# Two transformer layers on one core: expert sums kept in PSUM with the token weights on the gated tile, next layer's first scores beside the last experts, first FFN unit inside the last attention step

## The chip, the cores and the metric
The kernel runs on one core of a Trainium2 chip, as one launch. The metric is the device time of that core in microseconds; lower is better. PE is TensorE, DVE VectorE, ACT ScalarE, POOL GpSimd, SP the engine that issues most DMAs.

## What is computed
1024 tokens (2 batches of 512) of width 256 pass two layers, in float32. Layer 0 has attention with rotary positions over 16 heads of 16, then a shared FFN and 16 routed experts of which each token takes 4; layer 1 has causal attention and a plain FFN of 704.

```python
x = x + attention0(layernorm(x))            # 16 heads, rope, softmax, output projection
h = layernorm(x)
w, sel = route(h)                           # sigmoid scores, 2 of 4 groups, top 4 of 16, weights sum to 2.5
out = sum(cw[:, e] * (silu(h @ g[e].T) * (h @ u[e].T)) @ d[e].T for e in range(16))
x = x + out + shared_ffn(h)
x = x + causal_attention1(layernorm(x))
x = x + ((silu(h1 @ gate_w.T * gate_s) * (h1 @ up_w.T * up_s)) @ down_w.T) * down_s    # h1 = layernorm(x)
```

## The kernel before
Every engine has its own queue, written out by hand with semaphores between them; nothing is scheduled by a program, so what stands behind a waiting instruction in a queue waits too. Numbers are split in a high and a low part (float32r), and each product is three matmuls: high by high, low by high, high by low. Three helper lines (L335, L336, L337) issue them all.

**Attention.** A layer has 8 groups, each of 4 heads of one batch (groups 0 to 7 in layer 0, 8 to 15 in layer 1). `attention_step(layer, c)` runs in 16 small steps u for c = -1 to 7. It is a pipeline over three groups: group c + 2 is projected (`project`, L335 to L337), turned (`turn`, L397) and stacked; group c + 1 gets its scores (`scores`, L462), whose row maxima DVE takes (`reduce`, L800, and L806 with the causal mask) and writes negated into the query stack (`split_max`, L818 and L820); group c gets transposed scores (`scores_t`, L472), exponentials on ACT (L1128) and the values product (`values`, L485). The first group of layer 1, number `GROUPS`, is group 8. Step c = -1 has scores of the first group alone. Beside the groups run the features: a normed half of the tokens is transposed (L341), its high part cast by ACT (L1085), its low part taken by DVE (L741). Steps 3 to 6 also project the first batch out and normalise it.

**Normalisation.** DVE takes statistics (L704, L710, L712), then `root` computes 1/sqrt by a bit estimate and three Newton steps on 128x4 elements, each instruction waiting for the one before (L719 to L726). Then DVE (L735) or POOL (L1358) normalises four tiles.

**Experts and FFN.** There are 46 units of 128 hidden features: for each batch one shared and 16 routed in layer 0 (n = 0 to 33), and 6 in layer 1 (n = 34 to 45). A unit's weights (384 KB) are loaded by SP into one of two stages, cast by ACT (`we_hi`, L1189), and POOL computes the low part (`we_lo`, L1296). PE computes gate and up (12 matmuls of 512 columns), ACT the silu (L1207), DVE the gated tile (`hidden`, L982 or L984), ACT its high part (`h_hi`, L1212), POOL its low part (`h_lo`, L1367), and PE two units later the down product (12 matmuls of 256 columns). In layer 0 DVE then adds each expert's four tiles to the residual, times the token's weight (`add_down`, L1002, L1000 for the shared unit). In layer 1 the down products of all six units of a half are summed in PSUM. `second_batch_chain(layer, k, ...)` carries the second batch's attention output through the first units: k is the unit at which a part of it is issued.

PE's order in the expert loop before:

```python
for n in range(FFN_FROM):
    gate_up(n)
    if n >= 2:
        down(n - 2)
    second_batch_chain(0, n, 6)
```

## Time and profile before

| | |
|---|---|
| runs | 574.79 us median of 3 (573.64 to 576.34) |
| profiled execution | 570.64 us, span 568.9 us, mean granted clock 0.973 |
| PE busy | 518.0 us (91%) |
| DVE, ACT, POOL busy | 377.0, 316.4, 272.7 us |
| chain that ended last | PE 69%, DVE 19%, issue 5%, ACT 4%, POOL 2% |

Busy shares are averages over stages with different limits, so the stages are read one by one. A matmul's shown duration overlaps the next one's; the spacing of starts tells what it costs. "Idle before" is time in which the engine stood still ahead of an instruction, with the instruction that released it.

### The profile page before, as it was taken

What the parts mean: (1) busy time and instruction counts of PE and PEld (TensorE: products, weight loads), DVE (VectorE), ACT (ScalarE), POOL (GpSimd) and SP (SyncE); (2) the same over time, 40 slices, a digit from 0 to 9 for tenths busy, and PEclk for the clock granted to TensorE, in tenths of its full rate; (3) what the DMA queues carried; (4) which work ended last, traced back from release to release, by engine and by line L of the source; (5) the groups of instructions that cost most, each with busy time, mean ns of one, the idle gap of its engine ahead of it and who ended that gap; (6) DMA issues with size and microseconds to landing.
All of it is one profiled execution on the core that took longest, in us unless ns stands there. A gap on an engine that the chain in (4) does not pass through costs nothing.

```text
span 568.9 us, 9561 instructions
## 1 busy us (share of the span) xinstructions
PE 518.0 (91%) x3272; PEld 390.1 (69%) x3272; DVE 377.0 (66%) x1040; ACT 316.4 (56%) x583; POOL 272.7 (48%) x287
## 2 busy tenths in 40 slices
PE   6789999999989898989999999778899997899996
PEld 6666666566534487878878988665677675458785
DVE  4787677777693559578478455977877778416442
ACT  4138678777667643455444454246767775554541
POOL 8075442432331075657956577344432312426673
PEclk9969999999999998998999999979999999899999
DMA  8200000000100022221232222100000000002212
GB/s 274 94 0 1 2 10 1 2 0 1 57 1 29 0 84 84 84 84 56 85 107 61 85 85 84 56 1 1 1 2 1 2 1 1 2 1 84 84 57 74
DMA packets 10415, 24.69 MB, mean 43 GB/s; under 512 B 1664, under 2 KB 3200, under 8 KB 10368
## 3 DMA queue, kind: packets, MB, share of 16 engines
q1 hardware_dynamic: 10368, 24.10, 13.7%
q8 instruction: 26, 0.43, 0.3%
q14 instruction: 21, 0.17, 0.1%
HBM read 23.04 MB, written 1.05 MB: 42 GB/s over the span
## 4 chain that ended last, share of the span: by engine, by line
PE 69%; DVE 19%; issue 5%; ACT 4%; POOL 2%; DMA 1%; DVEq 0%; SPq 0%; ACTq 0%
PE psum L335 12%; PE psum L337 12%; PE psum L336 12%; PE psum L462 10%; PE psum L485 8%; PE psum L472 7%; PE psum L397 5%; DVE maxes L800 2%; PE psum L341 2%; DVE masked_scores L806 2%; DVE bn_stats L704 2%; ACT probsT L1128 2%; DVE resid L1002 2%; PE psum L449 1%; DVE std L726 1%
## 5 line engine op out<-in xcount | busy, mean ns | idle before, releaser
L1128 ACT ACTIVATE probsT<-psum 128x512 f32<-128x512 f32 (+3 forms) x256 | 128.5, 520 | 75.7 <-PE psum L472 74.1
L462 PE MATMUL psum<-kT,qT 128*128 128x512 f32 (+3 forms) x256 | 107.8, 426 | 19.1 <-DVE maxes L806 8.5
L1296 POOL TENSOR_TENSOR we_lo<-stage_w,we_hi 128x768 fp32r<-128x768 f32 x46 | 85.0, 1849 | 78.5 <-ACT we_hi L1189 78.0
L800 DVE TENSOR_REDUCE maxes<-psum 128x1 f32<-128x512 f32 x128 | 86.0, 686 | 32.4 <-PE psum L462 31.2
L472 PE MATMUL psum<-qT,kT 128*128 128x512 f32 (+3 forms) x256 | 95.0, 383 | 3.5 <-ACT probsT L1128 2.6
L462 PEld LDWEIGHTS psum<-kT,qT 128*128 128x128 f32 x256 | 49.6, 194 | 56.7 <-DVE maxes L800 27.6
L806 DVE CUSTOM_DVE_ANT_0 masked_scores<-psum,causal_mask 128x128 f32<-128x128 f32 (+3 forms) x128 | 60.9, 487 | 25.5 <-PE psum L462 25.0
L335 PE MATMUL psum<-xT_hi,we_hi 128*128 128x512 f32 x184 | 75.0, 408 | 0.0
L337 PE MATMUL psum<-xT_hi,we_lo 128*128 128x512 f32 x184 | 73.6, 400 | 0.0
L336 PE MATMUL psum<-xT_lo,we_hi 128*128 128x512 f32 x184 | 73.2, 398 | 0.0
L1367 POOL TENSOR_TENSOR h_lo<-probsT,h_hi 128x512 fp32r<-128x512 f32 x46 | 59.6, 1296 | 21.8 <-ACT h_hi L1212 21.8
L472 PEld LDWEIGHTS psum<-qT,kT 128*128 128x128 f32 x256 | 48.7, 192 | 25.3 <-issue 10.3
L485 PE MATMUL psum<-probsT,v_stack 128*32 128x512 f32 (+3 forms) x512 | 59.6, 538 | 1.5 <-ACT probsT L1128 0.9
L982 DVE TENSOR_TENSOR probsT<-psum,probsT 128x512 f32<-128x512 f32 x34 | 23.5, 690 | 56.3 <-ACT probsT L1207 56.2
L335 PE MATMUL psum<-we_hi,h_hi 128*128 128x256 f32 x184 | 53.1, 288 | 7.5 <-DVE resid L1002 6.7
L1207 ACT ACTIVATE probsT<-psum 128x512 f32<-128x512 f32 x34 | 20.3, 598 | 61.1 <-PE psum L337 61.1
L1002 DVE SCALAR_TENSOR_TENSOR resid<-psum,route_c,resid 128x256 f32<-128x256 f32 x128 | 52.8, 475 | 0.1
L1102 ACT CAST kT<-psum 64x512 fp32r<-64x512 f32 x64 | 37.0, 579 | 28.2 <-PE psum L397 27.2
L336 PE MATMUL psum<-we_lo,h_hi 128*128 128x256 f32 x184 | 52.6, 286 | 0.0
L337 PE MATMUL psum<-we_hi,h_lo 128*128 128x256 f32 x184 | 52.6, 286 | 0.0
L1334 POOL TENSOR_SCALAR_AFFINE_SELECT probsT<-probsT 128x512 f32<-128x512 f32 x32 | 20.3, 636 | 60.8 <-ACT probsT L1128 60.8
L1212 ACT CAST h_hi<-probsT 128x512 fp32r<-128x512 f32 x46 | 28.6, 621 | 30.4 <-DVE probsT L982 22.8
(147 smaller groups left out, 1041.4 us busy)
## 6 DMA issues: line engine op xcount, KB each, us to landing
stage_w<-in_stream_w SPq DMA_DIRECT2D x46, 384.0 KB, 3.1
stage_qkv<-in_wqkv SPq DMA_DIRECT2D x2, 768.0 KB, 5.7
resid<-in_x SPq DMA_DIRECT2D x2, 512.0 KB, 5.3
out<-resid SPq DMA_DIRECT2D x8, 128.0 KB, 2.0
b_qkv<-in_bqkv SPq DMA_DIRECT2D x2, 384.0 KB, 5.4
stage_wo<-in_wo SPq DMA_DIRECT2D x2, 256.0 KB, 5.8
b_o<-in_bo SPq DMA_DIRECT2D x2, 128.0 KB, 5.4
rope_tables<-in_rope SPq DMA_DIRECT2D x1, 256.0 KB, 7.9
```

Source lines behind the costliest of these rows:

```text
L335: pe.matmul(dst, left[0], right[0], start=start, stop=False, skip_group_check=skip)
L336: pe.matmul(dst, left[0], right[1], start=False, stop=False, skip_group_check=skip)
L337: return pe.matmul(dst, left[1], right[0], start=False, stop=stop, skip_group_check=skip)
L462: mm = pe.matmul(PS[:, BANK_S1[u % 2], 0:keys], QT[g % 2][:, h // 2, qt * P:(qt + 1) * P], KT[g % 2][:, h, 0:keys], start=True, stop=True)
L472: mm = pe.matmul(PS[:, BANK_S2[u % 2], q0:SEQ], KT[g % 2][:, h, kt * P:(kt + 1) * P], QT[g % 2][:, h // 2, q0:SEQ], start=True, stop=True)
L485: mm = pe.matmul(PS[32 * h:32 * h + 32, BANK_O, q0:SEQ], VS[g % 2][:, kt, h, :], PT[:, (4 * kt + h) % NRING, q0:SEQ], start=(kt == 0), sto ...
L800: dve.tensor_reduce(MX[g % 2][:, h, qt:qt + 1], PS[:, BANK_S1[u % 2], 0:keys], AX.X, ALU.max).then_inc(s1_reduced, 1)
L806: dve.tensor_tensor_reduce(out=masked[:, u % 2, 0:keys], in0=PS[:, BANK_S1[u % 2], 0:keys], in1=MASK[:, SEQ - keys:SEQ], scale=1.0, scalar ...
L1002: ins = dve.scalar_tensor_tensor(X[:, tile, :], y, RC[:, half, t, e - 1:e], X[:, tile, :], ALU.mult, ALU.add)
L1128: act.activation(PT[:, u % NRING, q0:SEQ], PS[:, BANK_S2[u % 2], q0:SEQ], ACT.Exp, scale=SCALE).then_inc(exp_done, 1)
L1296: pool.tensor_tensor(WE[n % WRING][1][:, :], stage_w[n % 2][:, :], WE[n % WRING][0][:, :].bitcast(F32), ALU.subtract).then_inc(we_lo, 1)
L1367: pool.tensor_tensor(H[1][:, :], HF[n % 2], H[0][:, :].bitcast(F32), ALU.subtract).then_inc(h_lo, 1)
```

## The change
Names and lines below are those of the changed file where they carry a +.

- **Expert sums.** The down products of all 17 units of a batch stay in one PSUM sum (`down_pair`, as in layer 1); DVE adds it once (`add_sums`). The token weights are put on the gated tile by one DVE product of 128x512 per routed unit (`scale_hidden`). The weights of a batch are transposed by PE (`turn_routes`), copied by ACT, stored to DRAM, and one row per expert is loaded spread over all partitions (`route_row`), three buffers deep.
- **Next layer's scores.** Groups 8 (`GROUPS`) and 9 are projected at units 22 to 25, group 8 is turned at 26 and 27, its scores stand between the parts of units 29 to 32, its maxima are turned at 33. Step c = -1 of layer 1 is gone; its other work goes to step 0, whose features move to step 1.
- **First unit.** `gate` and `up` of unit 0 (and of layer 1's first) stand in step 7 at u = 12 and 14. There the transposed scores go over four banks in place of two. The turned output of the last group follows after the step.
- **Root.** DVE makes only the estimate; 13 small instructions on POOL (`root`) do the Newton steps. Normalisations of the first half at step 6 go from POOL to DVE.
- **Smaller moves.** The output bias is added tile by tile, one per attention step. The second output pair of the second batch goes from k = 2 to k = 3. In layer 0 its transposes go from k = 6 to 7, in layer 1 they stay at 4. At the start the first activations come in three loads and the weights from ACT's queue; the second half's statistics stand ahead of the first projections' copy.

```diff
+            def route_row(n):
+                half, e, k = half_of(n), n % MOE_UNITS - 1, routed_before(n)
+                if e == 0:
+                    sp.wait_ge(wT_taken, half + 1)
+                    load(ROWS[half], WT[:, half, :], rows_stored[half])
+                    sp.wait_ge(rows_stored[half], 16)
+                need(sp, h_scaled, k - BRING + 1)
+                load(WB[k % BRING][:, :], ROWS[half, e].partition_broadcast(P), row_in[k % BRING])
             for n in range(2, UNITS):
...
                 load(stage_w[n % 2][:, :], stream_w[weights_of(n)], stream_in[n % 2])
+                if is_routed(n - 2):
+                    route_row(n - 2)
...
-                need(pe, exp_done, 16 * g + u - 1)
+                if g % GROUPS == GROUPS - 1:
+                    pe.wait_ge(exp_done, 16 * g + max(u - 3, 0))
...
+                    if c == 7 and u == 12:
+                        gate(FFN_FROM * layer)
+                    if c == 7 and u == 14:
+                        up(FFN_FROM * layer)
...
+            def turn_routes(half):
+                pe.wait_ge(routed, half + 1)
+                if half == 0:
+                    pe.wait_ge(h_done, 1)
+                for t in range(TPB):
+                    mm = pe.transpose(PS[0:EXPERTS, BANK_ROUTES[half], t * P:(t + 1) * P], RC[:, half, t, :], ident[:, :])
+                mm.then_inc(wT_ready, 1)
...
                 if k == 0:
-                    pe.wait_ge(ctx_done, GROUPS * layer + GROUPS - 1)
-                    turn_output(GROUPS * layer + GROUPS - 1, T1)
+                    features_there(context_fill(layer, 1, 0) + 1)
+                    turn_output(GROUPS * layer + GROUPS - 1)
...
                 if k == 2:
-                    project_out(layer, 1, 0, T1)
-                    project_out(layer, 1, 1, T0)
+                    project_out(layer, 1, 0)
+                if k == 3:
+                    project_out(layer, 1, 1)
...
-            for n in range(FFN_FROM):
-                gate_up(n)
+            second_batch_chain(0, 0, 7)
+            for n in range(1, FFN_FROM):
+                gate(n)
+                if 29 <= n < 33:
+                    scores(GROUPS, 4 * (n - 29))
+                up(n)
+                if 29 <= n < 33:
+                    scores(GROUPS, 4 * (n - 29) + 1)
                 if n >= 2:
-                    down(n - 2)
-                second_batch_chain(0, n, 6)
+                    down_pair(n - 2, 0)
+                if 29 <= n < 33:
+                    scores(GROUPS, 4 * (n - 29) + 2)
...
+                if n >= 2:
+                    down_pair(n - 2, 1)
+                if n == 1:
+                    turn_routes(0)
+                second_batch_chain(0, n, 7)
...
-                if n == 22:
+                if n == 21:
                     for c in range(CH):
                         norm_to_features(2, 0, c)
...
-            def add_down(n):
+            def scale_hidden(n):
+                k = routed_before(n)
+                dve.wait_ge(row_in[k % BRING], 16 * (k // BRING + 1))
+                dve.wait_ge(h_done, n + 1)
+                dve.tensor_tensor(HF[n % 2], HF[n % 2], WB[k % BRING][:, :], ALU.mult).then_inc(h_scaled, 1)
...
+            def add_sums(half):
+                n = MOE_UNITS * (half + 1) - 1
                 for t in range(TPB):
...
+                    dve.tensor_tensor(X[:, tile, :], PS[:, BANK_Y[t // 2], t % 2 * DM:(t % 2 + 1) * DM], X[:, tile, :],
+                                      ALU.add).then_inc(y_added, 1)
...
             for n in range(FFN_FROM):
+                if 29 <= n < 33:
+                    for j in range(2):
+                        reduce(GROUPS, 4 * (n - 29) + j)
                 hidden(n)
-                if n >= 2:
-                    add_down(n - 2)
-                second_batch_chain(0, n, 4, 6)
+                if is_routed(n):
+                    scale_hidden(n)
+                second_batch_chain(0, n, 7)
...
             def hidden_hi(n):
-                act.wait_ge(h_done, n + 1)
+                if is_routed(n):
+                    act.wait_ge(h_scaled, routed_before(n) + 1)
+                else:
+                    act.wait_ge(h_done, n + 1)
...
+            def root(l, half):
+                tiles = slice(TPB * half, TPB * (half + 1))
+                var, y, f = VE[:, tiles], SD[:, tiles], NEWTON[:, tiles]
+                pool.wait_ge(estimated, 2 * l + half)
+                step(pool.tensor_scalar(var, var, -0.5, None, ALU.mult))
+                for k in range(3):
+                    step(pool.tensor_tensor(f, y, y, ALU.mult))
+                    step(pool.tensor_tensor(f, f, var, ALU.mult))
+                    step(pool.tensor_scalar(f, f, 1.5, None, ALU.add))
+                    if k < 2:
+                        step(pool.tensor_tensor(y, f, y, ALU.mult))
+                pool.tensor_tensor(RSTD[:, tiles], f, y, ALU.mult).then_inc(rstd_ready, 1)
...
             for n in range(FFN_FROM):
                 unit(n)
...
+                if n == 3:
+                    root(1, 1)
+                if n == 14:
                     split_weights(3)
...
+                if n == 19:
+                    root(2, 0)
...
             for n in range(FFN_FROM, UNITS):
                 unit(n)
+                if n == FFN_FROM + 3:
+                    root(3, 1)
```

How the change moves instructions is seen best in the queues. First DVE at units 0 to 2 of the experts. Before (hidden product, reciprocal and context of the last group, low part of the second batch's features at L741, the shared unit's four sums at L1000):

```order
L982 TENSOR_TENSOR probsT<-psum,probsT 128x512
L878 RECIPROCAL rdenom<-psum 128x16
L884 TENSOR_TENSOR normed<-psum,rdenom 128x4x64
L982 TENSOR_TENSOR probsT<-psum,probsT 128x512
L741 TENSOR_TENSOR xT_lo<-psum,xT_hi 128x512
L982 TENSOR_TENSOR probsT<-psum,probsT 128x512
L1000 TENSOR_TENSOR resid<-psum,resid 128x256 x4
L893 TENSOR_TENSOR resid<-psum,resid 128x256 x4
```

And in the changed kernel at the same place:

```order
L1117 TENSOR_TENSOR probsT<-psum,probsT 128x512
L1015 RECIPROCAL rdenom<-psum 128x16
L1021 TENSOR_TENSOR normed<-psum,rdenom 128x4x64
L1117 TENSOR_TENSOR probsT<-psum,probsT 128x512
L1128 TENSOR_TENSOR probsT<-probsT,route_row 128x512
L876 TENSOR_TENSOR xT_lo<-psum,xT_hi 128x512
L1117 TENSOR_TENSOR probsT<-psum,probsT 128x512
L1128 TENSOR_TENSOR probsT<-probsT,route_row 128x512
L1029 TENSOR_TENSOR resid<-psum,resid 128x256 x2
```

The sums are gone; the scaling of unit 1, which waits for the first row of weights, now stands ahead of the low part of the features.

Second, DVE in the second FFN, units 2 to 4 of that stage. Before (L893 adds the projected output, L723 to L726 are the Newton steps, L984 is the hidden product; the steps between are like the two shown):

```order
L893 TENSOR_TENSOR resid<-psum,resid 128x256 x4
L704 BN_STATS bn_stats<-resid 128x6 x4
L710 BN_AGGR mean_var<-bn_stats 128x2 x4
L712 TENSOR_SCALAR var_eps<-mean_var 128x4
L719 TENSOR_SCALAR minus_half_var<-var_eps 128x4
L720 TENSOR_SCALAR std<-var_eps 128x4
L721 TENSOR_SCALAR std<-std 128x4
L723 TENSOR_TENSOR newton<-std 128x4
```

In the changed kernel:

```order
L1029 TENSOR_TENSOR resid<-psum,resid 128x256 x2
L1119 SCALAR_TENSOR_TENSOR probsT<-psum,stream_scale,probsT 128x512
L1029 TENSOR_TENSOR resid<-psum,resid 128x256 x2
L839 BN_STATS bn_stats<-resid 128x6 x4
L845 BN_AGGR mean_var<-bn_stats 128x2 x4
L847 TENSOR_SCALAR var_eps<-mean_var 128x4
L853 TENSOR_SCALAR std<-var_eps 128x4
L854 TENSOR_SCALAR std<-std 128x4
L1119 SCALAR_TENSOR_TENSOR probsT<-psum,stream_scale,probsT 128x512
L865 TENSOR_SCALAR normed<-resid,mean_var,rstd 128x256 x4
```

The second pair of residual adds has moved behind the next hidden product, and the Newton steps have left; the normalisation now waits for POOL.

Third, SP's queue around the second expert load of the loop, in the changed kernel (before, it held nothing but the 44 loads of weights there):

```order
L342 DMA stage_w<-in_stream_w 128x768 x2
L342 DMA route_rows<-masked_scores 16x512
L342 DMA route_row<-route_rows 128x512
L342 DMA stage_w<-in_stream_w 128x768
L342 DMA route_row<-route_rows 128x512
```

The store of the weights to DRAM and one row load per routed expert now stand between the loads.

## Rows read from the trace of the kernel before

**Rows 1.** Windows by stage: length, busy us by engine (instructions), granted clock, DMA.
```profile
core 0: us, PE busy (x) PEld busy (x) DVE busy (x) ACT busy (x) POOL busy (x), PEclk, DMA share, GB/s
23.50:40.90 17.40, 12.96 (x60) 9.56 (x60) 15.10 (x41) 3.58 (x7) 8.40 (x13) 0.77 0.00 0
...
175.70:193.40 17.70, 14.35 (x78) 5.58 (x78) 8.67 (x46) 11.12 (x22) 0.00 (x0) 1.00 0.00 1
193.40:357.20 163.80, 156.74 (x887) 135.17 (x884) 103.81 (x261) 76.86 (x118) 108.36 (x71) 0.98 0.27 80
357.20:375.70 18.50, 12.38 (x85) 10.39 (x84) 17.35 (x70) 3.54 (x7) 7.21 (x8) 0.87 0.09 27
...
492.90:505.80 12.90, 10.93 (x72) 5.29 (x68) 2.30 (x7) 7.74 (x19) 3.06 (x5) 0.87 0.01 2
```

**Rows 2.** Timeline of PE: start, us, what, idle before and its releaser.
```profile
27.98 0.50 PE L462 MATMUL psum<-kT,qT 128*128 128x512 f32 x1 [2.45 <-DVE maxes L800]
...
220.33 0.36 PE L335 MATMUL psum<-we_hi,h_hi 128*128 128x256 f32 x1 [1.78 <-DVE resid L1002]
...
257.07 0.36 PE L335 MATMUL psum<-we_hi,h_hi 128*128 128x256 f32 x1 [2.52 <-DVE resid L1002]
...
395.76 0.54 PE L397 MATMUL psum<-ident_r,q_stack 128*128 128x128 f32 x4 [1.72 <-DVE q_stack L820]
...
412.46 0.54 PE L397 MATMUL psum<-ident_r,q_stack 128*128 128x128 f32 x4 [1.52 <-DVE q_stack L820]
...
483.52 0.80 PE L462 MATMUL psum<-kT,qT 128*128 128x512 f32 x1 [2.52 <-DVE maxes L806]
...
529.52 1.06 PE L341 MATMUL psum<-ident,normed 128*128 128x128 f32 x8 [1.38 <-DVE normed L735]
```

**Rows 3.** Windows just behind two of those waits, columns as in rows 1.
```profile
220.70:224.00 3.30, 3.30 (x15) 3.01 (x15) 3.30 (x6) 0.57 (x1) 2.53 (x2) 0.50 0.00 0
...
395.80:399.00 3.20, 3.20 (x30) 2.66 (x31) 1.89 (x8) 1.21 (x3) 0.40 (x1) 1.00 0.00 0
```

**Rows 4.** Timeline of all engines in one expert unit.
```profile
226.36 0.60 ACT L1207 ACTIVATE probsT<-psum 128x512 f32<-128x512 f32 x1 [1.08 <-PE psum L337]
...
226.86 0.83 ACT L1189 CAST we_hi<-stage_w 128x768 fp32r<-128x768 f32 x1
...
226.99 0.69 DVE L982 TENSOR_TENSOR probsT<-psum,probsT 128x512 f32<-128x512 f32 x1 [0.79 <-ACT probsT L1207]
...
227.72 0.62 ACT L1212 CAST h_hi<-probsT 128x512 fp32r<-128x512 f32 x1
227.76 1.84 POOL L1296 TENSOR_TENSOR we_lo<-stage_w,we_hi 128x768 fp32r<-128x768 f32 x1 [1.10 <-ACT we_hi L1189]
...
228.70 0.40 PE L336 MATMUL psum<-xT_lo,we_hi 128*128 128x512 f32 x1
...
228.94 0.40 PE L337 MATMUL psum<-xT_hi,we_lo 128*128 128x512 f32 x1
...
229.56 1.29 POOL L1367 TENSOR_TENSOR h_lo<-probsT,h_hi 128x512 fp32r<-128x512 f32 x1
```

**Rows 5.** Line L1008, DVE's output sum: duration ns min/median/max.
```profile
L1008 DVE TENSOR_TENSOR resid<-resid,normed x4: 411/872/1510, 544.6 to 565.5; 128x256 f32<-128x256 f32 x4
```

**Rows 6.** POOL's groups by form, 40 to 160 us: busy us, mean ns, idle before.
```profile
L1345 POOL TENSOR_TENSOR rotated<-qkv,rope_tables 128x128 f32<-128x128 f32 x24 | 10.5, 460 | 0.0
L1347 POOL TENSOR_TENSOR roped<-roped,rotated 128x256 f32<-128x256 f32 x12 | 8.8, 737 | 0.9
...
L1377 POOL TENSOR_TENSOR resid<-resid,b_o 128x1024 f32<-128x1024 f32 x2 | 4.8, 2378 | 0.0
...
L1358 POOL TENSOR_SCALAR normed<-resid,mean_var,rstd 128x256 f32<-128x256 f32 x3 | 3.6, 1222 | 0.0
```

**Rows 7.** Timeline of DVE in the second FFN, residual adds and first Newton step.
```profile
519.71 0.76 DVE L893 TENSOR_TENSOR resid<-psum,resid 128x256 f32<-128x256 f32 x2 [0.68 <-PE psum L337]
...
523.04 0.16 DVE L723 TENSOR_TENSOR newton<-std 128x4 f32<-128x4 f32 x1
```

**Rows 8.** DMA issues: operation, count, KB each, median us to landing.
```profile
out<-resid SPq DMA_DIRECT2D x8, 128.0 KB, 2.0
```

More of the change, by code:

```diff
@@ L356, in features_there, with project_out @@
                 pe.wait_ge(xT_lo_done, n)
-            def project_out(layer, half, pair, bank):
+            def project_out(layer, half, pair):
                 if pair == 0:
@@ L365, in project_out @@
                     for c in range(CH):
-                        mm = product(PS[:, bank, j * DM:(j + 1) * DM], [w[:, c, t * P:(t + 1) * P] for w in XT],
+                        mm = product(PS[:, residual_bank(half, pair), j * DM:(j + 1) * DM],
+                                     [w[:, c, t * P:(t + 1) * P] for w in XT],
                                      [w[:, c, :] for w in WO], start=(c == 0), stop=(c == CH - 1))
@@ L598, in down_sum @@
[L598 to L611 removed]
+                factor(n, gate_bank(n), 0)
@@ new lines, in up, with factor @@
+            def up(n):
+                if n in (0, FFN_FROM):
+                    pe.wait_ge(ctx_done, GROUPS * (n // FFN_FROM + 1) - 1)
+                factor(n, up_bank(n), CH * P).then_inc(gu_ready, 1)
+            def factor(n, bank, w0):
+                W, half = WE[n % WRING], half_of(n)
+                for j in range(CH):
+                    mm = product(PS[:, bank, :], [w[:, w0 + j * P:w0 + (j + 1) * P] for w in W],
+                                 [w[:, j, cols_of(half)] for w in XT], start=(j == 0), stop=(j == CH - 1))
+                return mm
@@ L613, in router_logits @@
+            def down(n):
+                for pair in range(2):
+                    down_pair(n, pair)
             def router_logits(half):
@@ L900, in second_batch_chain @@
                     context_lo(layer, 1, 1)
-                if k == 2:
-                    for pair in range(2):
-                        residual(layer, 1, pair)
-                if k == norm_at - 1:
+                if k in (2, 3):
+                    residual(layer, 1, k - 2)
+                if k == 3:
                     dve.wait_ge(resid_done, TILES * (layer + 1))
@@ L1032, in _ @@
                 norm_lo(0, 0, c)
+            dve.wait_ge(x_in[2], 16)
+            for t in tiles_of(1):
+                statistics(t)
             for unit in range(2):
@@ L1038, in _ @@
             take_qT(0, 0)
-            dve.wait_ge(x_in[1], 16)
-            for t in tiles_of(1):
-                statistics(t)
-            variances(1)
-            root(0, 1)
             for c in range(-1, GROUPS):
```

560 lines of the change are left out of this document (320 added, 240 removed).

## The prediction

> **What bounds the kernel now.** I read the stage windows first, then TensorE's own timeline for its idle pieces, then the granted clock behind those, and last the rows of one expert unit. The chip works at two levels: where TensorE is fed it is the bound, and what can be won is its idle time and the half clock that follows. In the first-expert stage it is busy 156.74 of 163.80 us, in the stage that computes group 8's scores alone 12.38 of 18.50, in the last attention step of layer 0 14.35 of 17.70 [rows 1]. The idle pieces name their causes [rows 2]: 1.78 and 2.52 us for DVE's residual sums in the experts, 1.72 and 1.52 for a small DVE write to the query stack, 2.45 and 2.52 for DVE maxima that stood behind a root, 1.38 for the normalisation in the second FFN. After the 1.78 wait the granted clock was 0.50 (1.2 GHz); after the 1.72 wait it stayed 1.00 (2.4 GHz) [rows 3]. The low stretch after 220.7 holds for 3.3 us in its window, so a wait of 1.8 us or more costs another 1.7 us.
>
> An expert unit is 12 gate and up products, 0.24 us apart [rows 4], so 2.8 us, and 12 half-width ones, about 1.4 by difference from a period near 4.3 us (an estimate: 163.8 us, less 10.4 lost and some 8 of other work, over 34). POOL already spends 1.84 + 1.29 = 3.1 us of each [rows 4].
>
> **The change, part by part: what it wins.**
> (a) The 4 residual sums per expert leave DVE, 136 in all, and 8 come back; one scaling pass of 128x512 per routed expert comes, 32 in all. TensorE no longer waits for a bank of sums. The stage's 163.80 - 156.74 = 7.1 us idle [rows 1] and two low stretches of 1.7 go: **-10.4**.
> (b) Group 8's scores move beside experts 29 to 32 and its projections before them. The 18.50 us stage keeps its 12.38 of products, which only move; 6.1 idle goes. Its clock was 0.87, so 2.4 us of full speed were missing, part of them in the idle; I take 1.8: **-7.9**.
> (c) The add of the output bias is cut from one pass of 2.38 us to four of about 0.74 (the row of 256 elements) [rows 6]. The query-stack writes stalled behind it by 1.72 and 1.52 [rows 2]; 0.74 of lock would leave little: **-2.4**.
> (d) The second half's root leaves DVE ahead of the first scores: 2.45 us of TensorE's idle [rows 2], and part of a clock of 0.77 over 17.40 us [rows 1]. DVE paces that stage, so I count only 0.6 for the clock: **-3.1** (0 to -5; the loads at the start are now split over two queues and may land later by up to a microsecond).
> (e) The last attention step gets four banks for transposed scores and 2.8 us of gate and up products. Layer 0 has 17.70 - 14.35 = 3.3 idle, of which the last exponential's wait stays: -2.2. Layer 1 has 12.90 - 10.93 = 2.0 at a clock of 0.87: -1.9. **-4.1**.
> (f) Step 6 of layer 0 loses a root on DVE but waits for one on POOL: **-1.0** (0 to -3). In layer 1 the root must follow a mask on POOL and DVE waits for it at u = 5, so the 2.52 [rows 2] stays: 0.
> Won: 10.4 + 7.9 + 2.4 + 3.1 + 4.1 + 1.0 = 28.9.
>
> **What it adds.** The root is now 13 dependent small steps on POOL. No row shows one of 4 elements. POOL's products take 0.460 us for 128 elements and 0.737 for 256, a line that meets zero elements near 0.18, and a dependent one starts 0.9/12 = 0.08 later [rows 6]: 0.27 each, **3.5 us a root** (bounds: 2.4 at 0.18 without more, 6.0 if each costs what 128 elements cost, 13 x 0.46). On DVE the same work ran at 0.20 a step.
> (g) Where experts begin, everything hangs on the first row of weights. Let s be the end of the last values product. The turned output needs ACT's copy: TensorE waits 0.7. The weights are turned at s + 4.3, copied by ACT till 5.0, stored to DRAM and loaded back, twice a transfer of some 2.0 us (an output tile of 128 KB [rows 8]; bounds 1.5 and 3): s + 9.2. DVE's scaling of unit 1 stands there in its queue, and behind it the low part of the second batch's features; ACT's cast of unit 1 waits too, with the high part behind it. So the output projection, ready to run at s + 8.9, starts near s + 11.7: 2.8 idle, then a low stretch: 0.7 + 2.8 + 1.7 = **+5.2** (1 to 8).
> (h) At experts 14 and 15 POOL also splits the next layer's weights (3.5 and 1.3 us). A scaling that meets the 3.5 us pass waits for its end, and POOL's spare time per unit falls from 4.3 - 3.1 = 1.2 to 0.5. I follow the queue to weights 2.0 late for unit 17 and 18 together: **+2.0** (0 to 5).
> (i) Root of layer 1's first norm: statistics end 4.5 us after unit 19's gate and up, POOL ends unit 19 at 5.3 and the root at 8.8; then POOL goes straight to a 1.84 us weight pass, and the four DVE normalisations start behind it and end at 12. TensorE, one unit earlier than before, wants them at 9.9: 2.1 + 1.7 = **+3.8** (0 to 6).
> (j) Units 29 to 32 give DVE four masked maxima each beside hidden and scaling; a scaling behind a weight pass makes the next score late: **+1.5** (0 to 5).
> (k) Layer 1's step 0 gets the last sums and statistics on DVE (some 4 us in a step of 17 with 4 to spare): +1.0. The root and four normalisations of 1.22 [rows 6] follow the last mask on POOL, so step 1's features and first mask come late: 17 + 3.5 + 4.9 = 25.4 against 24.5 wanted, and the mask 1.2 after that: +2.2. **+3.2** (0 to 7).
> (l) Second FFN. The second output pair moves one unit later, to k = 3, and the transposes stay at k = 4. Now: residual at 519.71, Newton's steps from 523.04 [rows 7], so 3.3 us; then 3.5 on POOL; POOL's next weight pass again takes 1.84; four normalisations 1.4: 10.1. TensorE comes for them one unit, 4.2 us, after the pair: 5.9 idle and 1.7 of low clock, less today's 1.38: **+6.2** (1.5 to 9).
> Added: 5.2 + 2.0 + 3.8 + 1.5 + 3.2 + 6.2 = 21.9.
>
> Hidden: the 2 KB rows for experts 2 to 16 arrive a unit ahead; the rows of the second batch are stored long before; the scaling itself lies between hidden and cast with 7 us between an expert's gate products and its down product. Cover gone, each such pass would cost its 0.69.
>
> **Sum**: 28.9 - 21.9 = 7.0 saved. The profiled execution took 570.64 us (span 568.9), so it would be 563.6; the median of the runs is 574.79, 4.1 above the profiled one, and the saving is taken from that: **567.8 us**.
>
> **The lock.** DVE's one product with both inputs in SBUF against POOL took 0.411 us free and 1.510 with POOL's pass running [rows 5]. The new scaling is of that kind. In a unit DVE's hidden product ends at 226.99 + 0.69 = 227.68 and would free the scaling at about 227.71; POOL's weight pass starts at 227.76 [rows 4]. By 0.05 us DVE is first, and POOL only moves back 0.6, within its spare 1.2. The Trainium skill (SBUF — State Buffer, Who interferes with whom) says that issue order decides, and that the later of the two blocks fully. By that rule a turned order would make the last rival below true, near 578 us; the trace's 1.510 agrees with the blocking.
>
> **The rivals.**
> 1. The added waits stay small: roots at 2.4 us and rows that land early leave about 8 of the 21.9: 574.8 - 28.9 + 8 = 554. For it: many of the waits are differences of a microsecond that I followed. Against: in (l) even 2.4 leaves 4.8 idle. Chance 0.17.
> 2. The bounds of the root go the other way: at 5.2 us it adds 1.7 in (i), (k) and (l), 5 together: 573, no change. For it: POOL's tensor-scalar takes 1.22 for 256 elements where its product takes 0.74 [rows 6]. Chance 0.15.
> Forecast case: 0.50.
>
> **Numbers.** A measurement of this kernel tells 0.5% from no change, 2.9 us: faster is under 571.9, slower over 577.7. The forecast's own range is 560 to 574, and 0.47 of its 0.50 lies under 571.9. Faster: 0.47 + 0.17 + 0.01 = 0.65; slower: 0.16 of rival 3 and 0.02 of the second: 0.18; the rest, 0.17, same. The range takes in most of rivals 1 and 3: 553 to 580.
>
> **What would show it.** (a, b) no idle named after residual sums; a stage from the first expert to layer 1's step 0 near 174 us, against 182 before. (g) an idle piece of 2 to 4 us before the first projection with the output weights in the experts. (i, l) transposes waiting for DVE's normalisation, 2 and 6 us, each with POOL's weight pass between root and normalisation. Lock: scaling at 0.69 in most units, POOL's pass starting 0.6 later than now. Wrong if POOL's small steps are far from 0.27, or if the scaling's mean is over 1.5.

## The result and the profile after

The changed kernel takes **607.51 us** (median of 4 runs, 604.95 to 611.31), the kernel before 574.21 (571.67 to 576.34) on the same chip: ratio **1.057, 95% interval 1.052 to 1.063**, slower by 33 us. The forecast was 567.8, in a range of 553 to 580: wrong in sign, and outside the range. The profiled execution has a span of 606.3 us against 568.9 and a mean granted clock of 0.955 against 0.973.

I cut both profiles at the same events and set the differences beside the prediction's terms. The windows of the changed kernel that carry them, columns as in [rows 1], and behind them three of the kernel before:

```profile
core 0: us, PE busy (x) PEld busy (x) DVE busy (x) ACT busy (x) POOL busy (x), PEclk, DMA share, GB/s
0.00:29.70 29.70, 21.36 (x140) 20.59 (x141) 14.12 (x35) 8.24 (x14) 13.09 (x20) 0.89 0.56 176
29.70:45.00 15.30, 12.26 (x61) 8.75 (x62) 13.83 (x29) 5.64 (x11) 8.76 (x24) 0.82 0.01 2
...
197.10:395.70 198.60, 170.89 (x955) 146.63 (x956) 125.57 (x192) 81.39 (x129) 121.34 (x103) 0.95 0.35 110
395.70:521.20 125.50, 110.76 (x814) 79.59 (x813) 87.02 (x323) 77.38 (x175) 43.32 (x89) 0.96 0.01 3
...
537.60:596.30 58.70, 50.66 (x286) 43.86 (x284) 22.01 (x41) 25.20 (x38) 35.13 (x35) 0.94 0.18 54
```
```profile
23.50:41.90 18.40, 13.96 (x62) 10.14 (x62) 15.86 (x42) 4.33 (x9) 9.40 (x14) 0.76 0.00 0
...
193.50:376.70 183.20, 170.01 (x968) 146.06 (x968) 121.83 (x330) 81.16 (x126) 116.57 (x80) 0.97 0.25 74
376.70:491.80 115.10, 105.42 (x806) 76.08 (x805) 86.94 (x318) 78.39 (x176) 39.63 (x60) 0.98 0.00 1
```

| stretch | before us | after us | difference | the prediction's terms |
|---|---|---|---|---|
| start to first scores | 23.5 | 29.7 | +6.2 | 0 (to +1) |
| first scores | 18.4 | 15.3 | -3.1 | (d) -3.1 |
| steps of layer 0 to its last scores | 132.9 | 133.0 | +0.1 | (f) -1.0 |
| to the last values product (2.8 us of gate and up moved in) | 18.7 | 19.1 | +0.4 | (e) +0.6 |
| experts, to the scores of layer 1's second group (2.8 moved out) | 183.2 | 198.6 | **+15.4** | (a, b, g to j) -8.6 |
| layer 1's steps to the last scores | 115.1 | 125.5 | **+10.4** | (c, k) +0.8 |
| to the last values product (2.8 moved in) | 14.1 | 16.4 | +2.3 | (e) +0.9 |
| second FFN to its last unit (2.8 moved out) | 52.9 | 58.7 | +5.8 | (l) +3.4 |

The terms add up to -7.0, the stretches to +37.5. Three lines miss by more than 5 us. TensorE's wins are there: inside a batch no wait is left for residual sums (one of 1.08 us stands where the second batch's sums begin, at 304.85), and the query-stack waits of 1.72 and 1.52 [rows 2] are gone from their steps. What took their place on TensorE's timeline, with the idle time before each row in brackets:

```profile
210.36 0.55 PE L398 MATMUL psum<-wo_hi,xT_hi 128*128 128x256 f32 x1 [3.54 <-ACT xT_hi L1232]
...
265.96 0.77 PE L398 MATMUL psum<-xT_hi,we_hi 128*128 128x512 f32 x1 [3.62 <-DVE probsT L1117]
...
289.59 0.79 PE L398 MATMUL psum<-xT_hi,we_hi 128*128 128x512 f32 x1 [3.46 <-POOL we_lo L1470]
...
319.63 1.97 PE L404 MATMUL psum<-ident,normed 128*128 128x128 f32 x8 [4.64 <-DVE normed L865]
...
365.27 0.30 PE L536 MATMUL psum<-kT,qT 128*128 128x128 f32 x1 [3.35 <-ACT kT L1249]
...
371.45 0.30 PE L536 MATMUL psum<-kT,qT 128*128 128x128 f32 x1 [1.09 <-DVE maxes L941]
...
565.53 1.94 PE L404 MATMUL psum<-ident,normed 128*128 128x128 f32 x8 [6.74 <-DVE normed L865]
```

The releasers differ from row to row, so the rows alone don't name one cause. Four of the seven name DVE, and the groups by form (busy, mean ns) show what became slow on it; L1128 is the new scaling, L1117 the product with the silu just ahead of it:

```profile
L1128 DVE TENSOR_TENSOR probsT<-probsT,route_row 128x512 f32<-128x512 f32 x32 | 57.4, 1795 | 7.9 <-DMA route_row<-route_rows 4.7
...
L1117 DVE TENSOR_TENSOR probsT<-psum,probsT 128x512 f32<-128x512 f32 x34 | 23.4, 689 | 47.9 <-ACT probsT L1357 47.6
```

Same shape and engine, 0.69 against 1.80 us. One expert unit of the changed kernel, all engines, rows of TensorE left out, shows why:

```profile
330.62 0.60 ACT L1357 ACTIVATE probsT<-psum 128x512 f32<-128x512 f32 x1 [1.14 <-PE psum L400]
...
331.11 0.83 ACT L1335 CAST we_hi<-stage_w 128x768 fp32r<-128x768 f32 x1
...
331.25 0.69 DVE L1117 TENSOR_TENSOR probsT<-psum,probsT 128x512 f32<-128x512 f32 x1 [1.96 <-ACT probsT L1357]
...
332.01 1.84 POOL L1470 TENSOR_TENSOR we_lo<-stage_w,we_hi 128x768 fp32r<-128x768 f32 x1 [1.17 <-ACT we_hi L1335]
...
332.04 2.36 DVE L1128 TENSOR_TENSOR probsT<-probsT,route_row 128x512 f32<-128x512 f32 x1
...
334.43 0.62 ACT L1365 CAST h_hi<-probsT 128x512 fp32r<-128x512 f32 x1 [2.50 <-DVE probsT L1128]
```

POOL's weight pass starts at 332.01, 1.39 after the silu, as before the change (1.40, [rows 4]). DVE's hidden product ends at 331.94 and the scaling starts at 332.04: **0.10 us later, where the prediction had 0.03**. So POOL is first by 0.03 us, and the scaling ends at 334.40, 0.55 after POOL's pass. Over the 32 scalings the hand-over is 0.10 each time but in two, where a row or another write was awaited; at 236.0 us DVE was first by 0.01 and took 0.69, at 274.5 it was 0.01 late and took 2.40. 19 of the 32 took over 2.1 us. The Trainium skill (SBUF — State Buffer, Who interferes with whom) says that whichever of the two is issued later waits for the whole of the other; by this row the trace agrees, and rival 3, the way named for it, came true in those 19 units, though not in every one.

### The profile page after: what moved, and what is told of

The parts are those of the page before. It is cut to its first block, busy times and chain, and to the rows that moved or that the text cites. A ratio compares the mean times of both kernels' runs of the same rounds, so it can differ in the third digit from the quotient of the medians.

```text
span 606.3 us, 9480 instructions
## 1 busy us (share of the span) xinstructions
PE 528.5 (87%) x3280; PEld 399.9 (66%) x3280; DVE 380.4 (63%) x882; ACT 316.2 (52%) x586; POOL 286.3 (47%) x382
## 3 DMA queue, kind: packets, MB, share of 16 engines
q1 hardware_dynamic: 14896, 31.50, 16.6%
## 4 chain that ended last, share of the span: by engine, by line
PE 57%; DVE 18%; issue 8%; POOL 7%; ACT 6%; DMA 3%; SPq 0%; DVEq 0%; ACTq 0%; POOLq 0%
PE psum L398 9%; PE psum L400 9%; PE psum L399 9%; PE psum L536 8%; PE psum L566 7%; PE psum L553 7%; PE psum L468 4%; DVE maxes L935 3%; DVE probsT L1128 3%; DVE normed L865 2%; PE psum L404 2%; DVE masked_scores L941 2%; DVE probsT L1117 1%; POOL we_lo L1470 1%; DMA route_row<-route_rows 1%
## 5 line engine op out<-in xcount | busy, mean ns | idle before, releaser
L1470 POOL TENSOR_TENSOR we_lo<-stage_w,we_hi 128x768 fp32r<-128x768 f32 x46 | 86.5, 1881 | 76.1 <-ACT we_hi L1335 76.0
L536 PE MATMUL psum<-kT,qT 128*128 128x512 f32 (+3 forms) x256 | 106.1, 418 | 17.5 <-DVE maxes L941 7.4
L553 PE MATMUL psum<-qT,kT 128*128 128x512 f32 (+3 forms) x256 | 93.6, 382 | 3.0 <-ACT qT L1253 1.8
L536 PEld LDWEIGHTS psum<-kT,qT 128*128 128x128 f32 x256 | 49.4, 193 | 56.9 <-DVE maxes L935 24.6
L398 PE MATMUL psum<-xT_hi,we_hi 128*128 128x512 f32 x184 | 77.6, 422 | 9.4 <-POOL we_lo L1470 5.6
L400 PE MATMUL psum<-xT_hi,we_lo 128*128 128x512 f32 x184 | 75.2, 408 | 0.0
L399 PE MATMUL psum<-xT_lo,we_hi 128*128 128x512 f32 x184 | 75.1, 408 | 0.0
L1128 DVE TENSOR_TENSOR probsT<-probsT,route_row 128x512 f32<-128x512 f32 x32 | 57.4, 1795 | 7.9 <-DMA route_row<-route_rows 4.7
L1117 DVE TENSOR_TENSOR probsT<-psum,probsT 128x512 f32<-128x512 f32 x34 | 23.4, 689 | 47.9 <-ACT probsT L1357 47.6
L398 PEld LDWEIGHTS psum<-xT_hi,we_hi 128*128 128x128 f32 x184 | 36.4, 198 | 17.3 <-POOL we_lo L1470 6.9
L1249 ACT CAST kT<-psum 64x512 fp32r<-64x512 f32 x64 | 37.0, 578 | 16.6 <-PE psum L468 15.7
## 6 DMA issues: line engine op xcount, KB each, us to landing
stage_qkv<-in_wqkv ACTq DMA_DIRECT2D x1, 576.0 KB, 7.3
```

The lines of the kernel that those rows point to most:

```text
L398: pe.matmul(dst, left[0], right[0], start=start, stop=False, skip_group_check=skip)
L399: pe.matmul(dst, left[0], right[1], start=False, stop=False, skip_group_check=skip)
L400: return pe.matmul(dst, left[1], right[0], start=False, stop=stop, skip_group_check=skip)
L536: mm = pe.matmul(PS[:, score_bank(g, u), 0:keys], QT[g % 2][:, h // 2, qt * P:(qt + 1) * P], KT[g % 2][:, h, 0:keys], start=True, stop=True)
L553: mm = pe.matmul(PS[:, score_t_bank(g, u), q0:SEQ], KT[g % 2][:, h, kt * P:(kt + 1) * P], QT[g % 2][:, h // 2, q0:SEQ], start=True, stop=True)
L1128: dve.tensor_tensor(HF[n % 2], HF[n % 2], WB[k % BRING][:, :], ALU.mult).then_inc(h_scaled, 1)
```

## The experiments

Sixteen kernels. Each is given by its edit against its base, with its median and its ratio to the kernel before, measured beside it on the same chip. That kernel's median was 573.7 to 576.0 from chip to chip, so small differences between kernels of different chips are read from stages of the profiles instead. A stretch "units a to b" runs from the start of ACT's silu of unit a to that of unit b.

### The lock: on which bank, in which order, or not at all

`e1_psum_scale` puts the weights on the up product:
```
-dve.wait_ge(h_done, n + 1)
-dve.tensor_tensor(HF[n % 2], HF[n % 2], WB[k % BRING][:, :], ALU.mult).then_inc(h_scaled, 1)
+u = PS[:, up_bank(n), :]
+dve.wait_ge(gu_ready, n + 1)
+dve.tensor_tensor(u, u, WB[k % BRING][:, :], ALU.mult).then_inc(h_scaled, 1)   # ahead of hidden(n)
```

> The token weights go on the up product in PSUM (one input in PSUM, one in SBUF) while ScalarE makes the silu; the product of two SBUF tiles is gone. Lock theory: in the changed kernel VectorE's scaling is ready 0.03 us after GpSimd's weight pass has begun and takes 2.36 us in place of 0.69 in 18 of 32 units, and the waits of TensorE that this feeds in the experts (1.51, 3.62, 3.46, 3.35 and three of 1.09 us, with their half clock) go: 15 us faster, near 592 us (586 to 598), scaling's mean 0.69. Rival, the lock is absorbed (the stretches from 281 to 289 and 295 to 304 us run at 4.2 to 4.5 us a unit in spite of it) and the time went to the start and to layer 1: 4 us or less, over 603 us.

`e2_pool_later` only turns the order:
```
+pool.wait_ge(we_hi, n + 3)
+step(pool.memset(SPARE[:, :], 0.0))     # 128x16, in routed units
 split_expert(n + 2)
```

> Only the order is turned: one small memset of 128x16 and its wait stand ahead of GpSimd's weight pass in each routed unit, some 0.2 us. Lock theory, issue order decides: VectorE is first by about 0.15 us, scaling's mean falls from 1.80 to under 0.9, GpSimd's weight pass starts some 0.7 us later than now, and most of what the first run of this set wins is won here too: 590 to 598 us. Rival (the blocking goes by something else than who comes first, or GpSimd's delay costs as much): scaling's mean stays over 1.5, or the time stays over 603 us.

`e3_no_scale` drops the scaling:

> Leaves the token weights' product out (each expert's sum is unweighted), the rows still being loaded. It bounds what the scaling costs in all, the wait for the first row of weights with it: by the lock theory 17 us faster, near 590 us, within 3 us of the run with the product in PSUM; by the rival under 5 us.

Measured: **587.65** (ratio 1.023, 1.013 to 1.033), **591.89** (1.031, 1.020 to 1.041) and **579.23** (1.009, 1.005 to 1.013). The scaling by form in e1, then a unit of e2 on DVE and on POOL:

```profile
L1128 DVE TENSOR_TENSOR psum<-psum,route_row 128x512 f32<-128x512 f32 x32 | 22.3, 696 | 52.4 <-PE psum L400 31.6 <-DMA route_row<-route_rows 20.8
```
```profile
347.53 0.69 DVE L1118 TENSOR_TENSOR probsT<-psum,probsT 128x512 f32<-128x512 f32 x1 [2.84 <-ACT probsT L1358]
348.32 0.73 DVE L1129 TENSOR_TENSOR probsT<-probsT,route_row 128x512 f32<-128x512 f32 x1
```
```profile
348.45 0.11 POOL L1555 MEMSET spare<- 128x16 f32 x1
348.64 2.13 POOL L1471 TENSOR_TENSOR we_lo<-stage_w,we_hi 128x768 fp32r<-128x768 f32 x1
```

With one input in PSUM nothing is blocked (0.696). With POOL 0.2 us later DVE is first, takes 0.73, and POOL's pass takes 2.13 in place of 1.84: now POOL is the one that waits; the scaling's mean falls to 0.88. An instruction that does nothing useful won some 15 us. The rival (blocking absorbed) falls. The waits at 289.59, 319.63, 365.27 and the 1.09s are gone in e1; the one at 265.96 is 1.03, and the one at 210.36 is 4.56 in place of 3.54. e1 changes two things at once, the bank of the operand and the place of the scaling, which now stands ahead of the product with the silu. e2 changes the order alone, so the order is shown to be worth some 15 of the 20 us; which of e1's two changes won the rest is not shown. e3 was forecast within 3 us of e1 and is 8 lower: for the most part the wait for the row, below.

`e16_seven_locked` undoes e1's edit in a kernel where seven others have cleared the added waits (base `e14_seven`, below).

> The seven edits with the one that was worth most undone: the token weights go on the hidden tile again, a product of two tiles in SBUF. Lock theory: scaling's mean is again 1.7 to 1.9 us and the kernel is 15 to 20 us slower than the seven, near 581 us. Rival: the blocking cost so much because other waits stood around it, and by itself it is hidden in the slack of a unit: under 8 us.

Measured: **585.45** (1.016, 1.010 to 1.022) against 563.20 for its base on the same chip: 22.3 us. The stretch of the experts is 190.6 us against 169.1, so all of it lies there. Scaling in it:

```profile
L1148 DVE TENSOR_TENSOR probsT<-probsT,route_row 128x512 f32<-128x512 f32 x32 | 56.5, 1767 | 6.5 <-DMA route_row<-route_rows 3.4
```

Here too the scaling goes back behind the product with the silu, so the 22.3 us are the lock and that longer way together; e2 says that most of it is the lock. It is more than I had given it.

### The start

`e4_old_loads` (base: the changed kernel) puts back x in two pieces and one queue, and ACT's first cast of the weights behind the square root (the loads are shown):
```
-act.dma_start(stage_qkv[:, :, 0:GW], wqkv[0][:, :, 0:GW]).then_inc(wfirst_in, 16)
-act.dma_start(stage_qkv[:, :, GW:], wqkv[0][:, :, GW:]).then_inc(wqkv_in, 16)
-act.dma_start(ROPE[:, :, :, :], rope).then_inc(rope_in, 16)
+load(stage_qkv[:, :, :], wqkv[0], wqkv_in)
+load(ROPE[:, :, :, :], rope, rope_in)
```

> Only the loads at the start are put back: x in two pieces, layer 0's projection weights and rope tables in one queue behind x. First scores then start near 24.5 us in place of 29.70, which is about the time before, and the kernel is 5 us faster, near 602 us (600 to 604). Rival: VectorE paces what follows and the second half's statistics, now ahead of the first scores, keep it late: 2 us or less.

Measured: **602.80** (1.049, 1.038 to 1.058), first scores at 24.4: as expected. What the split start did, DVE then POOL of the changed kernel:

```profile
8.93 0.75 DVE L839 BATCH_NORM_STATS2 bn_stats<-resid 128x6 f32<-128x256 f32 x2 [1.62 <-DMA resid<-in_x]
...
10.79 3.67 DVE L865 TENSOR_SCALAR normed<-resid,mean_var,rstd 128x256 f32<-128x256 f32 x4
```
```profile
11.66 2.65 POOL L1466 TENSOR_TENSOR wqkv_lo<-stage_qkv,wqkv_hi 128x1152 fp32r<-128x1152 f32 x1 [2.31 <-ACT wqkv_hi L1330]
```

The second piece of x lets the last statistics start at 8.93 (all four ran from 6.13 before). The normalisation then meets POOL's weight split: four of 0.41 take 3.67 us. The same lock again, on an instruction with a single tile from SBUF. That is 1.4 us of late start and 2.3 of longer normalisation (the four took 1.39 from 9.36 on before). The other 2.5 us are TensorE's clock: it waited 2.51 us for the normalised tiles, and from 18 to 22 us it was granted 0.50, where the kernel before had 1.00 and e4 has 1.00 up to its first scores.

### Queue order at the first row of weights

`e5_chain_first` (base e1): in unit 1 the features of the second batch stand ahead of the scaling on DVE, and ahead of the cast on ACT.
```
+if n == 1:
+    second_batch_chain(0, 1, 7)
 if is_routed(n): scale_up(n)
 hidden(n)
```

> On the run with the weights on the up product in PSUM (587.65 us). In unit 1 alone, VectorE takes the low part of the second batch's features, and ScalarE the high part, ahead of the scaling that stands waiting for the first row of weights. Theory: the 4.56 us in which TensorE waits there for those features, and their 1.7 us of half clock, are bought by the queue order, not by the row: the output projection runs early and the kernel is 5 us faster, near 583 us (581 to 585), and the wait moves at most to unit 1's down product. Rival: the row, which lands 11 us after the last values product, is late for the next thing too, the whole chain of units waits, and less than 2 us is won.

Measured: **579.95** (1.014, 1.008 to 1.020). The stretch from the last values product to unit 6 falls from 38.2 to 32.2 us: what the row held up was the queue behind it. The gain is as expected or a little more, and the rival falls.

### Roots, and the second FFN

`e6_root_dve` (base e1): `ON_DVE = ((1, 1), (2, 0), (3, 1))`, the same steps on DVE. `e7_ffn_early` (base e1): `if k == 3 - layer: project_out(layer, 1, 1)`, with residual, statistics and root.

> On the same base. The roots of the second batch in layer 0, of layer 1's first norm and of the second FFN go back to VectorE (about 2.0 us each in place of 3.5 on GpSimd). If GpSimd's root is what the second FFN's wait of 6.74 us is made of beside the blocked normalisation, that wait falls to 4 to 5 us and the kernel to 585 us (583.5 to 586.5). Rival: in the experts nothing waits for a root any more and VectorE's hidden products now stand behind one: no gain, 587 us or more.

> On the same base. In the second FFN the second pair of the output projection goes back to stand right behind the first, one unit (4.2 us) earlier, with its residual, its statistics and its root, which stays on GpSimd. The wait of 6.74 us falls to 2 to 3 us with the half clock behind it shorter or gone: 582.5 us (581 to 585). Rival: GpSimd's weight passes, which block the normalisation, move with it and give back half: 585 us or more.

Measured (the two kernels ran on another chip than e1): e6 **581.79** (1.017, 1.011 to 1.023), e7 **585.20** (1.022, 1.015 to 1.030). In e6 the wait of the second FFN falls from 6.74 to 5.56, less than forecast, and units 19 to 22 take 14.8 us in place of 16.6. The whole gained some 4 to 6 us, where 2.7 were expected. In e7 it falls to 4.99 only: the rival. DVE, then POOL:

```profile
537.40 4.85 DVE L865 TENSOR_SCALAR normed<-resid,mean_var,rstd 128x256 f32<-128x256 f32 x4
```
```profile
535.91 1.84 POOL L1470 TENSOR_TENSOR we_lo<-stage_w,we_hi 128x768 fp32r<-128x768 f32 x1
537.71 1.31 POOL L1556 TENSOR_TENSOR h_lo<-probsT,h_hi 128x512 fp32r<-128x512 f32 x1
538.99 1.84 POOL L1470 TENSOR_TENSOR we_lo<-stage_w,we_hi 128x768 fp32r<-128x768 f32 x1
540.80 1.31 POOL L1556 TENSOR_TENSOR h_lo<-probsT,h_hi 128x512 fp32r<-128x512 f32 x1
```

Four normalisations take 4.85 us, one for each of POOL's passes.

`e8_five` joins e1, e4, e5, e6 and e7.

> All five together: weights on the up product in PSUM, the features ahead of the scaling in unit 1, three roots on VectorE, the second FFN's pair early, and the start's loads put back. If they add up (5, 2, 5 and 4.7 us on 587.65), 571 us (567 to 575), with the kernel before at 574 to 576. What layer 1's attention lost, some 9 us, stays lost in it.

Measured: **571.33** (0.997, 0.993 to 1.001), the level of the kernel before. `e10_ffn_norm` (base e8) normalises one unit earlier: `if k == 4 - layer: normalise(...)`.

> On the same base. In the second FFN the four normalisations stand one unit earlier in VectorE's queue, right behind the root. Of the 4.89 us for which TensorE waits there, some 2 us lie between the root and the first normalisation. Theory: the wait falls to 2 to 3 us, 569 us (568 to 570.5). Rival: GpSimd's passes block the normalisations wherever they stand, no gain, over 570.5 us.

Measured: **566.26** (0.990, 0.985 to 0.994), more than forecast. The wait is 1.38, as before the change [rows 2]. DVE, then POOL, of e10:

```profile
521.18 1.71 DVE L872 SCALAR_TENSOR_TENSOR std<-newton,std 128x4 f32<-128x4 f32 x1
...
524.07 2.33 DVE L879 TENSOR_SCALAR normed<-resid,mean_var,rstd 128x256 f32<-128x256 f32 x4
```
```profile
521.02 1.84 POOL L1487 TENSOR_TENSOR we_lo<-stage_w,we_hi 128x768 fp32r<-128x768 f32 x1 [3.99 <-ACT we_hi L1355]
524.89 1.36 POOL L1573 TENSOR_TENSOR h_lo<-probsT,h_hi 128x512 fp32r<-128x512 f32 x1 [2.02 <-ACT h_hi L1382]
```

### The second batch's rows

In e8, DVE stood 7.23 us for the first row of the second batch, which the prediction called stored long before: its store stands in SyncE's queue at unit 18. `e9_rows_early` stores it at unit 14 (base e8); `e13_store_behind` behind unit 15's row (base e14); in both the four sums also stand ahead of unit 18's scaling. The first three added lines are e9's, the last three e13's (which keeps the first batch's store for n == 1):
```
+if n in (1, 14):
+    sp.wait_ge(wT_taken, n // 14 + 1)
+    load(ROWS[n // 14], WT[:, n // 14, :], rows_stored[n // 14])
 need(sp, h_scaled, k - BRING + 1)
 load(WB[k % BRING][:, :], ROWS[half, e].partition_broadcast(P), row_in[k % BRING])
+if n == 15:
+    sp.wait_ge(wT_taken, 2)
+    load(ROWS[1], WT[:, 1, :], rows_stored[1])
```

> On the run with five edits (571.33 us). The second batch's weights are stored to DRAM behind unit 14 in SyncE's queue in place of unit 18, so that the first row of that batch arrives a unit ahead like the others, and its four sums stand ahead of unit 18's scaling. There VectorE stood 7.23 us for that row and TensorE 2.94 us for the sums. Theory: both waits go, with the half clock behind them: 4 us, 567 us (565.5 to 569). Rival: the queue of units caught up behind it anyway, under 1.5 us.

> All eight edits, with the second batch's weights stored behind the row of unit 15 in SyncE's queue. With the store behind unit 14 that unit's own row stood behind the store and came late: VectorE waited 5.82 us for it. Theory: the queue order was all of it, the waits at units 14 to 16 (3.3 us of TensorE) go, those at unit 17 to 19 (2.9 us) stay away: 2 to 5 us below the seven edits of the next run, 558 to 562 us. Rival: the store reads what ScalarE and GpSimd are late with at units 14 to 16 anyway (the next layer's weights are split there), and nothing is won over the seven, within 1 us of it.

Measured: e9 **576.13** (1.005, 1.000 to 1.009), some 5 us slower than e8; e13 **562.99** (0.980, 0.976 to 0.984), equal to e14. In e9 the store waited for the turned weights till 261.41, and unit 14's own row behind it; SyncE's queue, then DVE:

```profile
261.41 0.32 SPq L343 DMA_DIRECT2D route_rows<-masked_scores  x1
261.77 0.42 SPq L343 DMA_DIRECT2D route_row<-route_rows  x1
```
```profile
266.08 0.70 DVE L1145 TENSOR_TENSOR psum<-psum,route_row 128x512 f32<-128x512 f32 x1 [5.82 <-DMA route_row<-route_rows]
```

Units 13 to 17 took 21.6 us in place of 16.0. In e13 they take 16.0, units 17 to 19 8.5 in place of 10.3, and units 19 to 22 17.6 in place of 16.1: given back at once. Both expectations of a gain fail; that the store in front of unit 14's row was what made e9 slow is borne out.

### Layer 1's steps

`e11_two_banks` (base e8): fills and output projections in banks 6 and 5 at 8 and 13 again (`FIRST_FILL, SECOND_FILL = 8, 13`, `(T0, T2)` for `(T0, T0)`, waits as before the change). `e14_seven` is e10 with that, `e12_eight` adds e9's edit, `e15_root21_dve` is e14 with (2, 1) in `ON_DVE`.

> On the same base. The two feature fills and the two output projections of a batch in the attention steps go back to two banks (6 and 5) and to their old places, 8 and 13 in place of 7 and 11 of a step, as before the change. Theory: the waits of TensorE in layer 1's steps for the key copies (0.77 twice) and for the features in the bank that the next transposes want (1.37 twice, 0.93) go, and layer 1 from its second scores on is 5 us shorter: 566.5 us (564.5 to 569). Rival: those steps are longer for another reason (maxima, clock), under 1.5 us.

> All three on that base. If they add up: 571.3 less 4, 2 and 5, 560 us (557 to 564), 2% under the kernel before. If they only shift waits, over 566 us.

> The five edits with the earlier normalisation in the second FFN and the fills in two banks, the second batch's store left where the change put it. Adding up: 571.3 less 5.1 and 2.2, 564 us (562 to 566). Rival: the 571.3 and the later runs are of different calls and the fills won nothing: 566 us or more.

> On the seven edits: the root of layer 1's first norm for the second batch goes to VectorE too (step 0 of layer 1), GpSimd keeps the normalisations. In the changed kernel step 1 of layer 1 is 20.4 us long where it was 16.9, with TensorE waiting 1.28 us for GpSimd's normalisation. Theory: the root on GpSimd (3.5 us, ended 3.4 us before the last normalisation) is what makes that step late, and it gets 1.5 to 3 us shorter: 1.5 us or more below the seven. Rival: VectorE's masked maxima pace step 0, ten more instructions of it make step 0 longer by as much: no gain.

Measured: e11 **569.15** (0.995, 0.990 to 1.000), e12 **564.76** (0.989, 0.976 to 1.002), e14 **563.20** (0.979, 0.975 to 0.984), e15 **564.22** (0.981, 0.977 to 0.985). e11 won 2 us, not 5: against e8, its steps 3 to 5 took 49.4 us in place of 54.7, as expected, but steps 1 and 2 took 37.2 in place of 35.0, and no run says why. e12 was expected at 557 to 564 and missed it by a little; e14 came as added up. Steps 3 to 5 of layer 1 take 16.4, 17.0 and 19.9 us after the change, 15.2, 16.0 and 18.2 in e14, and 15.1, 15.9 and 17.8 before: those waits were the fills. In e15 step 1 shrinks from 20.1 to 18.9 and step 0 grows from 17.5 to 19.9: the rival. Steps 0 and 1 keep some 4 us over before; I have no run that says whether the sums, the statistics or POOL's normalisation hold them.

**e14 is the best version with e13: 2.1% under the kernel before (interval 1.6 to 2.5%)**, 7% under the changed one. Its windows for the experts and for layer 1's steps:

```profile
195.20:364.30 169.10, 162.54 (x960) 141.29 (x957) 93.28 (x212) 82.76 (x130) 112.42 (x77) 0.99 0.40 128
364.30:484.70 120.40, 107.33 (x814) 77.66 (x812) 86.25 (x323) 77.04 (x174) 43.72 (x89) 0.97 0.02 5
```

## Why the prediction was wrong, step by step

- **The lock: the failed step.** "By 0.05 us DVE is first": the hand-over from DVE's hidden product to DVE's next was taken as 0.03, and is 0.10 (also in e2, where nothing blocks it). An order decided by 0.05 us between two hand-overs, one of which no row read for it showed, is a toss, and had 0.18 on one side. e2 shows the cause, and e1 and e16 agree with it. Rival 3 priced the lock at 10 us; it cost some 15 by e2, and with the scaling's place 20 to 22 by e1 and e16. The rival charged every unit 0.3 to 0.4 us. Where TensorE had more of its own work it cost nothing: units 22 to 26 take 22.3 us in the changed kernel, with scalings of 2.36 us, and 22.3 in e1. The loss sits where DVE or POOL had other work: (h) units 13 to 17 take 22.0 us, 19.0 in e2, 16.0 in e1 and 17.3 before; (j) units 26 to 33 take 43.1, 34.9 in e2 and 34.6 in e1. The 2.0 and 1.5 of these terms assumed a free scaling, and rival 3 did not add them again at the higher load.
- **(i): the normalisation, not the scaling.** Units 19 to 22 take 21.1 us, and 16.6 in e1. But they take 21.9 in e2 and 19.3 in e3, which has no scaling, with a wait of TensorE for the normalised tiles of 4.49 and 4.09 there (4.64 in the changed kernel, where 2.1 stood). What was mis-sized is the normalisation: the term had one pass of POOL, 1.84, and then 1.4 for all four. In the changed kernel, in e3, and in the kernel before:

```profile
314.29 5.28 DVE L865 TENSOR_SCALAR normed<-resid,mean_var,rstd 128x256 f32<-128x256 f32 x4 [2.69 <-POOL rstd L1542]
```
```profile
295.45 5.30 DVE L865 TENSOR_SCALAR normed<-resid,mean_var,rstd 128x256 f32<-128x256 f32 x4 [3.05 <-POOL rstd L1537]
```
```profile
299.45 3.20 DVE L735 TENSOR_SCALAR normed<-resid,mean_var,rstd 128x256 f32<-128x256 f32 x4
```

  The kernel before already showed more than 1.4 beside POOL's passes: 3.2 in the experts and 2.3 in the second FFN. In e1 the first row of the second batch came late (6.75 us of DVE) and shifted the units, and the four took 3.87; that the wait is gone there is in part luck of the order.
- **(a), (b)** The wins are real once the lock is gone: e14's experts take 169.1 us, with group 8's work in them, against 183.2 before (2.8 us of which moved out). A wait for the first batch's sums is left, 2.73 us in e14.
- **(c)** The two waits went. **(d)** -3.1 came out to the tenth, by luck in its parts: TensorE's idle time fell by 1.4 us (4.4 to 3.0) and its products by 1.7 at a clock of 0.82 for 0.76, where 2.45 and 0.6 stood. The loads cost 6.2 where "up to a microsecond" stood: what the prediction left out there is the later second piece of x, the lock on the normalisation and the half clock behind TensorE's wait. **(e)** Layer 0 right (-2.4 for -2.2), layer 1 -0.5 for -1.9, and no run says why. **(f)** nothing for -1.0.
- **(g)** 3.54 + 0.8 us of TensorE's wait for 3.5 forecast: the mechanism was right; the second DMA was issued 1.6 us after the first, and the scaling started 3.7 after that, where twice 2.0 stood. But "the rows of the second batch are stored long before" was false.
- **(k)** Steps 0 to 2 take 53.7 us against 49.8 with (c)'s 2.4 won inside: 6.3 for 3.2, inside its bounds. What no term held is that both fills now share bank 6: 4 us in steps 3 to 5. Step 6 takes 18.5 us against 16.6, and no run says why.
- **(l)** 6.74 for 5.9, with root, pass and normalisation in the order named; pass and four normalisations took 3.8 together, where 3.2 stood. The root was sized right:

```profile
L1539 POOL TENSOR_SCALAR newton<-newton 128x4 f32<-128x4 f32 x21 | 5.3, 252 | 1.9
...
L1538 POOL TENSOR_TENSOR newton<-newton,var_eps 128x4 f32<-128x4 f32 x21 | 4.2, 199 | 1.6
```

  0.20 to 0.25 and 0.08 between, 0.28 to 0.33 a step and some 3.7 us a root against 0.27 and 3.5, so the roots of 2.4 and 5.2 us in rivals 1 and 2 both fall. What kept the stretch long is where the normalisation stands: beside four of POOL's passes it took 4.85 us in e7, and 2.33 in e10, where it began in a pause of POOL of 2.02 us.
- **The clock.** "A wait of 1.8 us or more costs another 1.7 us" held behind most long waits of the changed kernel and not behind one. Behind 3.46 us of idle the granted clock was 0.50 for 3 us and more, and so it was behind 3.62 and 4.64; behind 3.35 us it stayed 1.00:

```profile
289.60:292.60 3.00, 3.00 (x7) 2.42 (x8) 1.62 (x2) 1.27 (x2) 3.00 (x3) 0.50 0.45 131
```
```profile
365.30:368.30 3.00, 3.00 (x19) 2.74 (x20) 1.36 (x5) 1.26 (x2) 0.00 (x0) 1.00 0.18 70
```

## What to carry over

Where two engines block each other and a few hundredths of a microsecond decide who is first, price both orders, and the worse one at the places where either engine has other work; or keep one operand in PSUM, where these runs never showed a block: here that, with the scaling's earlier place, was worth 20 us. Before a wait is added to an in-order queue, list what stands behind it there: the store one place too early cost 5 us, the features behind the first row 6. When a change makes many small moves, cut the profile by its events and test them one by one: the large moves of this one were gains.

## What the runs showed of the hardware

- A DVE pass with one tile from SBUF (the normalisation, 0.41 us free) is held by POOL's passes too: 4.85 us for four, 3.67 at the start. So is one of 128x4 elements, which reads two tiles: 1.71 us in place of 0.16 while POOL's pass ran from 521.02 to 522.86.
- Products with one input in PSUM never showed it: 34 of the product with the silu took at most 0.69 us, 11 of them over one of POOL's passes, and in e1 the 32 scalings at most 0.70, 7 of them so (passes of over 1 us are counted).
- The block works both ways: POOL's pass grew from 1.84 to 2.13 when DVE's product was ahead.
- A DVE product of 128x512 into SBUF hands over to the next on DVE after 0.10 us; the root's small steps on DVE, before the change, after 0.03.
- A row of 2 KB read from DRAM into 128 partitions (256 KB) landed 3.5 us after its issue in the median.
